# Input loads ahead of the on-chip copies, and the feed-forward weight quantised early in the head

### What is the reference?

```python
Q, K, V = (split_heads(x @ w, 16) for w in (qw, kw, vw))   # head dimension 16
score = einsum('bhqd,bhkd->bhqk', Q, K) / sqrt(256) - NEG * (1 - causal)
attn = merge_heads(softmax(score) @ V) @ ow
x = layernorm(x + attn)
xq, xs = _mx_quantize(x);  wq, ws = _mx_quantize(weight)   # max |.| of 32 / 7.5, nearest value of the grid
x = layernorm(x + (xq * xs) @ (wq * ws).T + bias)
```

### What does the change do?

SyncE now issues the loads of the second key half, of the second half of the queries' input, of the feed-forward weight and of the bias right behind the first loads; before, they came behind the copies of the first projections. The item `quantise` moves from the end of the head to a place behind the first value projection, and `weights` (transpose on TensorE, copy on ScalarE) to a place behind the second key projection.

```diff
     first = [("wake", WAKE_FIRST, 0), *halves(q00), low(q00), ("queries", 0), *halves(k00), low(k00), *stack(k00),
-             ("load", "second"), *halves(v[0]), *halves(v[1]), *halves(q10), low(q10), stage(q10),
-             *halves(k10), low(k10), *stack(k10)]
+             *halves(v[0]), ("quantise",), *halves(v[1]), *halves(q10), low(q10), stage(q10),
+             *halves(k10), low(k10), *stack(k10), ("weights",)]
...
-    first += [*both[:max(0, len(both) - len(ahead) + AHEAD)], ("empty_sums",), ("quantise",), ("weights",)]
+    first += [*both[:max(0, len(both) - len(ahead) + AHEAD)], ("empty_sums",)]
...
             load(cut[:], cut_d, const_in)
 
-            def more(which):
-
-                for k in range(2, S // CH):
-                    load(*keys_of(k), k_in[k])
-                load(xqT[:, :, CH:], by_block(xq_t)[:, :, CH:], q_in[1])
-                load(w_f[:], by_block(fw), f_in)
-                load(bias[:, 0], fb.partition_broadcast(P), bias_in)
+            for k in range(2, S // CH):
+                load(*keys_of(k), k_in[k])
+            load(xqT[:, :, CH:], by_block(xq_t)[:, :, CH:], q_in[1])
+            load(w_f[:], by_block(fw), f_in)
+            load(bias[:, 0], fb.partition_broadcast(P), bias_in)
...
-            run({"load": more, "stage": stage, "stack": stack, "queries": queries, "sums": sums, "norm2": norm2})
+            run({"stage": stage, "stack": stack, "queries": queries, "sums": sums, "norm2": norm2})
```

### What does the profiler show before the change?

One profiled execution on the slowest core, in us unless ns is written; L12 is line 12 of the kernel. 1 busy time (PEld: TensorE's weight loads), 2 busy tenths in 40 slices (PEclk: granted clock), 3 DMA queues, 4 the chain that ended last, 5 costly groups with the idle time before them and its releaser, 6 DMA issues.

```text
span 362.1 us, 5461 instructions; the slowest of 8 cores (354.6 to 362.1 us)
## 1 busy us (share of the span) xinstructions
PE 317.9 (88%) x1898; PEld 185.1 (51%) x1898; DVE 246.8 (68%) x512; ACT 186.7 (52%) x370; POOL 91.1 (25%) x122
## 2 busy tenths in 40 slices
PE   4992599408898999999999999999999999999894
PEld 1471367106454555455656554656554555565452
DVE  6101087466999988887888788887866618945755
ACT  1131205015334567775758776475878656656413
POOL 9601303121231130012432003333000323502532
PEclk9697599957999999999999999999999999999999
DMA  7699996993001014000101000100000000000001
GB/s 202 155 121 151 282 155 122 143 156 40 2 4 42 0 53 143 0 3 1 45 4 43 4 0 2 31 17 2 2 0 2 0 5 1 2 31 29 3 0 58
DMA packets 12347, 18.57 MB, mean 51 GB/s; under 512 B 1696, under 2 KB 5664, under 8 KB 12320
## 3 DMA queue, kind: packets, MB, share of 16 engines
q1 hardware_dynamic: 11808, 18.09, 25.7%
q10 hardware_dynamic: 512, 0.13, 0.2%
HBM read 8.39 MB, written 2.62 MB: 30 GB/s over the span
## 4 chain that ended last, share of the span: by engine, by line
PE 68%; DVE 14%; DMA 7%; issue 5%; SPq 2%; POOL 1%; ACT 1%; ACTq 0%; POOLq 0%; DVEq 0%
PE psum L722 19%; PE psum L693 18%; PE psum L744 17%; DMA xqT<-in_xq_t 7%; DVE tops L1017 6%; PE psum L651 4%; SPq L529 2%; PE psum L662 2%; DVE psum L1012 1%; PE psum L827 1%; PE psum L797 1%; PE psum L786 1%; PE psum L760 1%; PE psum L803 1%; DVE shifted L982 1%
## 5 line engine op out<-in xcount | busy, mean ns | idle before, releaser
L896 ACT ACTIVATE probs<-psum 128x512 f32<-128x512 f32 (+4 forms) x302 | 155.4, 557 | 87.3 <-PE psum L722 81.0
L1017 DVE TENSOR_REDUCE tops<-psum 128x2 f32<-128x1024 f32 x96 | 113.6, 1221 | 23.7 <-PE psum L693 23.4
L722 PE MATMUL psum<-q_st,k_st 128*128 128x512 f32 (+7 forms) x432 | 119.4, 351 | 0.8 <-ACT probs L896 0.5
L693 PE MATMUL psum<-k_st,q_st 126*128 126x512 f32 (+1 forms) x320 | 102.6, 408 | 6.6 <-DVE tops L1017 5.1
L722 PEld LDWEIGHTS psum<-q_st,k_st 128*128 128x128 f32 x432 | 74.0, 190 | 62.4 <-ACT probs L896 41.9
L1012 DVE CUSTOM_DVE_ANT_0 psum<-psum,edge 128x256 f32<-128x256 f32 (+1 forms) x128 | 68.0, 586 | 38.2 <-PE psum L693 37.7
L1159 POOL TENSOR_TENSOR probs<-probs,cut 128x256 uint32<-128x256 uint32 x64 | 48.5, 762 | 149.1 <-ACT probs L896 145.3
L744 PE MATMUL psum<-probs,v_st 128*17 128x512 f32 (+7 forms) x864 | 79.6, 440 | 1.1 <-POOL probs L1159 1.1
L693 PEld LDWEIGHTS psum<-k_st,q_st 126*128 126x128 f32 x320 | 55.3, 195 | 28.1 <-DVE tops L1017 10.5
L744 PEld LDWEIGHTS psum<-probs,v_st 128*17 128x17 f32 x864 | 14.4, 95 | 21.9 <-ACT probs L896 10.2
L651 PE MATMUL psum<-xqT,w_q 128*128 128x512 f32 x16 | 11.3, 843 | 13.2 <-DMA xqT<-in_xq_t 13.2
(11 more groups left out here) (79 smaller groups left out, 187.7 us busy)
## 6 DMA issues: line engine op xcount, KB each, us to landing
k_st<-parts_k SPq DMA_DIRECT2D x24, 256.0 KB, 9.6
q_st<-q_parts SPq DMA_DIRECT2D x36, 64.0 KB, 2.5
xT<-in_x_t SPq DMA_DIRECT2D x4, 512.0 KB, 12.2
q_parts<-parts_q SPq DMA_DIRECT2D x3, 512.0 KB, 9.3
xqT<-in_xq_t SPq DMA_DIRECT2D x2, 512.0 KB, 12.0
x_res<-in_x_own SPq DMA_DIRECT2D x1, 1024.0 KB, 5.8
q_st<-parts_q SPq DMA_DIRECT2D x6, 128.0 KB, 4.6
out<-result SPq DMA_DIRECT2D x3, 256.0 KB, 2.2
```

What stands on the lines that cost most here:

```text
L693: last = nc.tensor.matmul(slot(item)[:, half, :keys], q_st[:TOP_ROW, n % QBUFS, p, half, at:at + P], k[:TOP_ROW, pair, kc * CH:kc * CH + k ...
L722: last = nc.tensor.matmul(slot(use)[:, 0, at * cols:(at + 1) * cols], k[:, pair, kb * P:(kb + 1) * P], q_st[:, n % QBUFS, p, half, columns ...
L896: nc.scalar.activation(probs[:, s % PROBS, h + 1 - n:h + 1, columns(s)], slot(use)[:, 0, :n * cols].rearrange("p (h q) -> p h q", h=n), AC ...
L1017: last = nc.vector.tensor_reduce(top, slot(item), AX_X, ALU.max)
```

### How long did it take before?

| what | before |
|---|---|
| time, median of 3 | 363.42 us |
| the profiled execution: time / span of core 6, the slowest | 363.97 us / 362.1 us |
| spans of the eight cores | 354.6 to 362.1 us |
| busy: PE / DVE / ACT / POOL | 88% / 68% / 52% / 25% |
| head, 8 to 30 us: PE busy, granted clock, DMA share | 20.88 of 22 us, 0.85, 0.88 |
| 30 to 40 us | 0.47 of 10 us, 0.59, 1.05 |
| 40 to 68 us | 27.43 of 28 us, 0.90, 0.94 |
| 68 to 82 us | 0.77 of 14 us, 0.67, 1.00 |
| 82 to 110 us | 24.76 of 28 us, 0.92, 0.12 |
| 110 to 350 us | 233.27 of 240 us, 0.99, 0.06 |

### Faster or slower?

Faster: a run takes 3.1% less time than it did.

| what | before | after |
|---|---|---|
| time, median of 4 runs | 363.73 us | 353.82 us |
| ratio, 95% interval | | 0.9694 [0.9635, 0.9754] |
| the profiled execution: time / span of the slowest core | 363.97 / 362.1 us (core 6) | 353.07 / 351.3 us (core 3) |
| spans of the eight cores, mean | 354.6 to 362.1, 358.3 us | 345.3 to 351.3, 348.4 us |

The ratio leaves out one disturbed run of 365.75 us that the median of 353.82 us includes, and takes in a further one of 350.61 us; so 0.9694 x 363.73 = 352.6 us, and the gain is about 10 to 11 us.

What follows compares the result with a forecast made beforehand. The prediction took the shift rows' store and the last bank to bound the head, and TensorE the rest from 82 us: 363.4 - 9.5 = 353.9, a little less if transfers end earlier, so 353.5 us, range 350 to 357.5.

Steps and rivals of the forecast that it cites:

- The first score comes at 72.5 us, 9.5 us less: End of the head: without quantisation and transposes there, the shift rows' store holds the first scores until about 72.5 us.
- 11.0 us under way: End of the head: the shift rows' store, issued at 61.12 us, takes 11.0 us, so about 72.5 us.
- The wait for the queries' input goes: Head, ended at 39.84 us: early loads remove TensorE's 9.53 us wait for the second half of the queries' input.
- a wait for the transposed weight's copy on ScalarE comes in its place: Head: the weight's copy stands on ScalarE behind the last key projection's copies, which ended at 37.1 us; no size given.
- TensorE goes on at about 40 us: Middle of the head: the second piece goes at about 40 us, so TensorE gains nothing here.
- The loads push the key stores back by 2 to 3 us: Head: about 1.9 MB of loads need 5 us or more at some 380 GB/s, delaying the first keys' stores 2 to 3 us.
- The loads bring the sum next to nothing: Whole sum: if the transfers end earlier too, a little less than 353.9 us, namely 353.5 us.
- From 82 us on TensorE is the limit: Behind the head: the order is the same and TensorE is the limit, so the 9.5 us gain stays.
- The way in which it could have ended otherwise: Head: loads hold up stores by 6 us, delaying TensorE, rows and bank; 9.5 us eaten up, 365 us; slower 0.03.

### Why was the prediction right in its sum, and where a step missed?

The prediction was 353.5 us, and 353.82 us was measured (352.6 by the ratio). The main cause is the one it named. Before the change, the quantisation of the feed-forward weight (nine VectorE operations, 6 us) and its four transposes stood in order between the copy that frees the last projection's PSUM bank and the first attention scores. Means of the eight cores: the bank was freed at 71.0 us and the first score came at 78.6 us; after the change these are 70.6 and 69.5 us. The score now comes before the bank is free, as it waits only for the store of the shift rows (the softmax's shift, written into `q_st`): it starts 0.09 us behind that store's landing on every core, and the landing comes at 69.4 us in the mean. With the two items moved to their new places and all loads left late, the kernel took 0.9792 of its time before, about 7.6 us less, although VectorE then waited for the late weight. With the loads late, the two items moved a little further back and the transposed weight copied by VectorE instead of ScalarE, it took 0.9759, 8.8 us less. With the early loads alone it took 0.9906, 3.4 us less. The change as a whole takes 0.9694, about 11 us less.

Step by step, each as the prediction had it and then as measured:

- The first score comes at 72.5 us, 9.5 us less. It was 9.1 us less in the mean of the cores and 8.7 us between the two slowest cores (81.97 to 73.24 us). The prediction added 11.0 us under way to an unchanged issue time of the shift rows' store. Neither stayed: the store was issued at 60.1 us in the mean instead of 58.0 and was 8.7 to 9.0 us under way on the slowest core, and the two differences cancel. The 11.0 us isn't the store's own length: the same two 8 KB stores for the later chunks took 1.8 to 1.9 us on the slowest core before. The time under way goes with the key copies in flight. In all eight kernels measured the rows landed, in the mean of the cores, between 1.2 us before and 0.6 us after the last of the six 256 KB key copies issued around them, although they were issued anywhere from 54.8 to 66.5 us. From before to after the copies' landing hardly moved (69.5 and 69.0 us), nor did the rows' (69.4 us both). No run moved the store alone, so that the copies hold it is inferred. The term was right in its sum, but by luck in its parts.
- The wait for the queries' input goes, a wait for the transposed weight's copy on ScalarE comes in its place, and TensorE goes on at about 40 us. This is what happened. The wait was 3.05 us on the slowest core and 2.9 to 4.5 us on all, and the second queries' projection started at 39.6 us in the mean, 37.0 before. TensorE itself gained nothing at this place, as predicted.
- The loads push the key stores back by 2 to 3 us. From before to after it was more: the first key copies on ScalarE, which wait for those stores, ended at 38.4 us in the mean instead of 34.5, so 4.0 us later, and SyncE issued the first of those stores at 19.9 us instead of 15.9. But executions differ here. Over four kernels with the early loads this copy ended at 36.4 to 38.4 us, over four with late loads at 34.5 to 35.7; the means, 37.7 and 35.0 us, are 2.7 us apart, within the 2 to 3 us predicted. On each of the 16 DMA engines "descriptors are consumed in ring order" within one issuing engine's queue (the Trainium skill, DMA: Bandwidth & Descriptors, section Queues, rings and completion order). The trace agrees in that the key stores, issued behind the loads, landed later (the first six at 36.9 us instead of 32.9).
- The loads bring the sum next to nothing ("a little less", 0.4 us). This step failed. Alone they brought 3.4 us (ratio 0.9906, interval 0.9869 to 0.9942): the transfers filled slices that had stood at 74 and 58 GB/s, and the copies' chain, which frees the last bank, ended 1.0 us earlier in the mean. The profiled executions show only that 1.0 us; over all executions the mean span of the eight cores fell by 2.6 us, and which rows the rest of it sits in stays open. The early loads are also what makes the early place of the quantisation cheap. With the two items at the change's places but the loads late, VectorE waited for the weight until 41 us on one core (it landed at 38.9 us in the mean), and the kernel took 0.9792, worse than the change by an interval that doesn't overlap with it (0.9763 to 0.9822 against 0.9635 to 0.9754).
- From 82 us on TensorE is the limit, so the gain stays. The span behind the first score was 279.8 us before and 278.9 after. The clock may be part of the extra 0.9 us, which no run shows by itself: before, the granted clock was 0.50 at 81 to 84 us (1.2 GHz) after 13.64 us without work; after, it was 0.91 in the first 3 us of the scores and 0.64 in the next 4, behind a wait of only 3 us. The first score took 0.78 us then and 0.47 us now. The Trainium skill (TensorE: Matmul & The Clock Gate, section Part 1: The HAM clock gate) says that the default state of the clock is the throttled one and that activity releases it. The trace agrees with 0.50 after the long wait; the 0.64 stands in a stretch in which TensorE was busy for 4.00 of 4 us, and why it fell there isn't shown.
- The way in which it could have ended otherwise, the loads' delay reaching the end of the head, didn't come. The delay and the new wait together did reach TensorE in the middle (2.1 us at the end of its part), but the copies and the shift rows' store end the head, not TensorE. When VectorE took over the weight's copy in the changed kernel, TensorE ended its part 5.3 us earlier and the time stayed the same (ratio 0.9674, interval 0.9636 to 0.9712).

Every one of the eight cores had waited at least 12.7 us before the transposes, and the spans of 345.3 to 351.3 us after the change all lie below the 354.6 to 362.1 us of before. So the gain was on every core, and the maximum over cores moved with the mean.

### What carries over to other kernels?

Look for work whose result is needed late but which stands, by program order, between a resource's release and the first work of the main stage; here 6 us of vector work and four transposes cost about 9 us in the mean of the cores. When it is moved into a stage with slack, check three things: its input must be there (late loads: 0.9792 instead of 0.9694), the in-order engine that drains it must not be blocked by an older wait (TensorE waited 1.9 to 8.1 us where the copy stood behind key copies on ScalarE), and its buffer must not share a ring with work that follows at once. Before spending effort on an engine's wait, ask what ends the stage: removing TensorE's wait ended its part 5.3 us earlier and the run no earlier. And before taking a transfer's time to landing as its price, see what is in flight with it.

### What did the runs show of the hardware?

Two things weren't expected. A small store lands with the large copies in flight around it. The two 8 KB stores of the shift rows took 11.0 us to land at the end of the head of the kernel before, beside six copies of 256 KB, and 1.8 to 1.9 us for the later chunks, with none of these in flight. In the five kernels in which they were issued behind the last of the copies, by 1.4 to 9.6 us, they landed 0.3 to 1.0 us after it on every core.

The second: a tiny VectorE operation depends on what GpSimd does at that moment. Scaling the 16 block maxima took 1.28 us at the end of the head, where it overlapped GpSimd's subtractions (74.51 to 76.99 us), and 0.17 us at its new place, where GpSimd was idle. On all 16 cores of the two kernels that quantise at the end it took 1.28 to 1.29 us and ended 0.03 us behind a GpSimd instruction; on the 48 cores of the six others, with GpSimd idle, it took 0.17 to 0.18 us. Timeline rows of core 6 before and of core 3 after:

```profile
74.51 2.48 POOL L1137 TENSOR_TENSOR parts_k<-heads,parts_k 128x512 fp32r<-128x512 f32 x2 [9.58 <-ACT heads L852]
...
75.73 1.28 DVE L960 TENSOR_SCALAR block_scale<-block_max 128x16 f32<-128x16 f32 x1
```

```profile
32.29 0.17 DVE L958 TENSOR_SCALAR block_scale<-block_max 128x16 f32<-128x16 f32 x1
```

The Trainium skill (SBUF — State Buffer, section Terms) describes a port pair shared by VectorE and GpSimd that is held for a whole instruction while the other blocks. The durations and the common end fit that, but no run here took the overlap away by itself.

One difference between the profiled executions before and after can't be put down to the loads, though it looks like their effect. SyncE took 0.47 to 1.16 us over the cores to issue the identity's load before and 0.98 to 2.66 us after. But the further loads are issued only behind it, one kernel with late loads shows up to 2.01 us, and another with early loads 0.55 to 1.59 us. With the landing of the value weights it is the same: 7.3 to 10.3 us before and 7.7 to 14.6 us after, but up to 15.8 us in a kernel with late loads.
